# Cross-attention and spline FFN: q and k of two batches in split f32r, and the order of the seams between batches

## The edit

Four things change together. The q and k products of batches 2 and 3 are each three f32r products of high and low parts (`split_w` once, `split_ctx` for each batch, in the space of the probabilities' halves); batches 0 and 1 stay fp32. The four `xm` stages stand together behind the first down tile, and `gather_halves` behind them. The statistics of the next batch's x stand behind `split_x` in every batch (before: behind the softmax in batch 3 and behind the half splits in the others). The down products and tails of token tiles 1 to 3 are spread among the transposes, the projection and the q and k products, and the last normalisation stands behind `down_split`.

```diff
+WHOLE = 2
-            return zdbank if (b, t) == (B - 2, NT - 1) else obank[t]
+            return zdbank if t == NT - 1 and b < B - 1 else obank[t]
-        xn2, xn2T, xn2r, xm = xT, prob, xh, qk
+        xn2, xn2T, xn2r, xm = xT, prob, xh, prob
+        ch, cl = ph[:, 0:2], pl[:, 0:2]
...
             st.down_nodes()
+            st.split_w()
...
             st.project(b)
             if a is not None:
-                st.qk(a)
+                st.qk(a, 0)
+                if b:
+                    st.down_tail(b - 1, 2)
+                st.replicate(b)
+                st.qk(a, 1)
+                if b:
+                    st.down_tail(b - 1, 3)
...
                     st.softmax(a, t)
-                if a == B - 1:
-                    for t in range(NT):
-                        st.tile_stats(a, t)
...
-            if a == B - 1:
-                st.stats(a)
...
                 st.split_x(a)
+                for t in range(NT):
+                    st.tile_stats(a, t)
+                st.stats(a)
...
             st.half_split(b)
             st.down(b, 0, range(13, 16))
...
-            if not last:
+            if a is None:
                 st.down(b, 1, range(0, 16))
...
+            st.mean_shift(a)
+            for t in range(4):
+                st.xm(a, t)
+            st.gather_halves(b)
+            for t in range(4):
+                st.add_xm(a, t)
             st.down_split(b)
...
+            st.last_norm(a)
+            if a < B - 1:
+                st.split_ctx(a + 1)
+            for t in range(1, 3):
+                st.down(b, t, range(0, 16))
             for t in range(2):
-                st.down_tail(b, t)
...
+                st.norm_t(a, t)
+                st.cast_t(a, t)
+            if a < B - 1:
+                st.down(b, 3, range(0, 8))
+            else:
+                st.down_tail(b, 0)
+            for t in range(2, 4):
+                st.norm_t(a, t)
+                st.cast_t(a, t)
+            if a < B - 1:
+                st.down(b, 3, range(8, 16))
+                st.down_tail(b, 0)
+            st.down_tail(b, 1)
...
+                def split_w():
+                    act.wait_ge(s["wqk_in"], 2 * 16)
+                    nc.scalar.activation(wh[:], wqk[:], ACT.Copy).then_inc(s["w_hi"], 1)
+
+                def split_ctx(b):
+                    act.wait_ge(s["ctx_in"], 16 * (b + 1))
+                    act.wait_ge(s["xm_mm"], NT * b)
+                    for c in range(CTX // P):
+                        nc.scalar.activation(ch[:, c], ctxT[:, c], ACT.Copy).then_inc(s["ctx_hi"], 1)
...
+                        pool.wait_ge(s["ctx_hi"], CTX // P * (b - WHOLE) + c + 1)
+                        G.tensor_tensor(cl[:, c], ctxT[:, c], ch[:, c].bitcast(f32), ALU.subtract).then_inc(s["ctx_split"], 1)
...
+                            mm(abank[n][:], wh[:, n, c], ch[:, c], start=c == 0, stop=False)
+                            mm(abank[n][:], wl[:, n, c], ch[:, c], start=False, stop=False)
+                            last = mm(abank[n][:], wh[:, n, c], cl[:, c], start=False, stop=c == CTX // P - 1)
```

More of the change, by code:

```diff
@@ L252, in xattn_spline_ffn_kernel @@
         wqk = sb("wqk", [P, 2, CTX // P, DK], f32)
+        wh, wl = (sb(n, [P, 2, CTX // P, DK], f32r) for n in ("wh", "wl"))
         bqk = sb("bqk", [DK, 2], f32)
@@ L267, in xattn_spline_ffn_kernel @@
         ctxT = sb("ctxT", [P, CTX // P, TOK], f32)
-        qk = sb("qk", [P, 2, TOK], f32)
         x0 = sb("x0", [P, NT, HID], f32)
@@ L301, in xattn_spline_ffn_kernel @@
         win = sb("win", [P, 2, HID], f32, prep)
-        sb("pad5", [P, 2 * HID], f32, prep)
+        qk = sb("qk", [P, 2, TOK], f32, prep)
         win_h, win_hl = (sb(n, [P, 2, HID], bf16, prep) for n in ("win_h", "win_hl"))
@@ L353, in xattn_spline_ffn_kernel @@
             knot_in out_stored
-            consts_set warm_set gather_set win_hi win_split power_done node_mm node_hi node_done
+            consts_set warm_set gather_set w_hi w_split ctx_hi ctx_split win_hi win_split power_done node_mm node_hi node_done
             jump_sums jump_k2 jump_c jump_d jump_hi jump_split res_mm res_mul res_done
@@ L412, in attention_only @@
             st.split_x(0)
-            st.qk(0)
+            for n in range(2):
+                st.qk(0, n)
             st.node_weights(3)
@@ L446, in attention_only @@
             st.add_xm(0, 3)
+            st.last_norm(0)
             for r in range(11, 13):
@@ L558, in ffn @@
             st.down(b, 0, range(13, 16))
-            last = a == B - 1
-            if not last:
+            if a is None:
                 st.down(b, 1, range(0, 16))
[L562 to L573, removed]
-                st.down_split(b)
[L575 to L579, removed]
+                st.gather_halves(b)
+                st.down_split(b)
+                st.down(b, 2, range(0, 16))
@@ L580, in ffn @@
                 for t in range(2):
                     st.down_tail(b, t)
[L582 to L586, removed]
-                return
[L588 to L592, removed]
-            st.down_split(b)
[L594 to L597, removed]
@@ L598, in ffn @@
-            st.down(b, 2, range(0, 16))
-            for t in range(2):
-                st.down_tail(b, t)
[L601 to L612, removed]
@@ L613, in ffn @@
-            if a is not None:
-                st.cast_t(a, 3)
+                st.down(b, 3, range(0, 16))
+                for t in range(2, 4):
+                    st.down_tail(b, t)
+                return
+            st.mean_shift(a)
+            for t in range(4):
+                st.xm(a, t)
+            st.gather_halves(b)
+            for t in range(4):
+                st.add_xm(a, t)
+            st.down_split(b)
+            st.last_norm(a)
+            if a < B - 1:
+                st.split_ctx(a + 1)
@@ new lines, in ffn @@
+            for t in range(1, 3):
+                st.down(b, t, range(0, 16))
+            for t in range(2):
+                st.norm_t(a, t)
[4 more added lines that the diff above has]
+                st.down_tail(b, 0)
+            for t in range(2, 4):
+                st.norm_t(a, t)
[3 more added lines that the diff above has]
+                st.down_tail(b, 0)
@@ L672, in _ @@
                 if b < B - 2:
-                    sp.wait_ge(s["qk_mm"], 2 * b + 4)
+                    if b + 1 < WHOLE:
+                        sp.wait_ge(s["qk_mm"], 2 * b + 4)
+                    else:
+                        sp.wait_ge(s["ctx_split"], CTX // P * (b + 2 - WHOLE))
                     sp.dma_start(ctxT[:], d["ctxT"][b + 2]).then_inc(s["ctx_in"], 16)
@@ L692, in split_windows, with qk @@
                     nc.scalar.activation(win_h[:, a], win[:, a], ACT.Copy).then_inc(s["win_hi"], 1)
[L694 to L705, removed]
+                def split_w():
[6 more added lines that the diff above has]
+                        nc.scalar.activation(ch[:, c], ctxT[:, c], ACT.Copy).then_inc(s["ctx_hi"], 1)
+                def qk(b, n):
+                    act.wait_ge(s["qk_mm"], 2 * b + n + 1)
+                    if first(b):
+                        if n == 0:
+                            act.wait_ge(s["bqk_in"], 2 * 16)
+                        dst = qk_[:, n]
+                    else:
+                        dst = qkr[:, n, 0]
+                    nc.scalar.activation(dst, abank[n][:], ACT.Identity, bias=bqk[:, n:n + 1]).then_inc(s["qk_done"], 1)
                 def tile_stats(b, t):
@@ L786, in add_xm, with last_norm @@
                                          scale=rstd1[:, t:t + 1]).then_inc(s["xm_scaled"], 1)
+                def last_norm(b):
+                    pass
                 def cast_t(b, t):
@@ L861, in split_windows, with split_w, split_ctx, qk @@
                     V.scalar_tensor_tensor(win_hl[:, a], win_h[:, a], g_winlow, win[:, a], ALU.mult, ALU.add).then_inc(s["win_split"], 1)
-                def qk(b):
-                    if not first(b):
[L865 to L869, removed]
+                def split_w():
+                    pass
+                def split_ctx(b):
+                    pass
+                def qk(b, n):
+                    if not first(b):
+                        dve.wait_ge(s["qk_done"], 2 * b + n + 1)
+                        V.scalar_tensor_tensor(qkr[:, n, 1], abank[n][:], bqk[:, n:n + 1], qkr[:, n, 0].bitcast(f32), ALU.add, ALU.subtract).then_inc(s["qk_low"], 1)
                 def tile_stats(b, t):
@@ L979, in add_xm, with last_norm @@
                         normalise(b, t - 1)
-                    if t == NT - 1:
-                        normalise(b, t)
+                def last_norm(b):
+                    normalise(b, NT - 1)
                 def cast_t(b, t):
@@ L1051, in split_windows, with split_w, split_ctx, qk @@
                     pass
-                def qk(b):
-                    if not first(b):
-                        Stages.replicate(b - 1)
+                def split_w():
```

(34 more changed lines are left out.)

## The computation

```python
def attn(teacher_logits, teacher_features, Wq, bq, Wk, bk):   # xattn
    query = einsum('bnc,dc->bnd', teacher_features, Wq) + bq   # 4 batches, 512 tokens, c=256, d=128
    key = einsum('bnc,dc->bnd', teacher_features, Wk) + bk
    attention = softmax(einsum('bnd,bmd->bnm', query, key), axis=-1)
    return einsum('bln,bmn->blm', teacher_logits, attention)   # 512x512 by 512x512

x = x + attn(_layernorm(x), ctx_1024, Wq, bq, Wk, bk)
# FFN 512 -> 2048 -> 512; the three weights are Catmull-Rom splines of short control vectors
h = _layernorm(x)
x = x + einsum('bsi,hi->bsh', silu(h @ gate_w.T) * (h @ up_w.T), down_w)
```

## Baseline

| what | value |
|---|---|
| median of 3 runs | 265.21 us (264.01 to 266.26) |
| the profiled execution's own time | 266.26 us |
| its span | 264.5 us |
| TensorE busy | 247.9 us (94%) |
| VectorE, ScalarE, GpSimd busy | 190.4, 122.2, 116.1 us |
| TensorE busy from 72 to 120 us, and from 126 to 173 us | 48.00 of 48.00 us, 47.00 of 47.00 us |
| batch 2's energy to the first transpose (in the FFN of batch 1) | 133.05 to 140.93 us |
| batch 3's energy to the first transpose (in the FFN of batch 2) | 186.16 to 195.20 us |
| last basis product, then 19 down products, then the first xm product, FFN of batch 1 | 150.08, 151.10, 153.30 us |
| one xm stage of twelve products | 106.60 to 109.32 us |
| granted TensorE clock, 60 us to the end | 1.00 |

### Profiler output for the unedited kernel

How to read it: one execution, slowest core, us unless ns; L and a number is a source line. 1 busy time by engine, 2 the same in 40 slices (tenths; PEclk the granted TensorE clock), 3 DMA queues, 4 the chain that set the end, 5 groups by cost and what they waited for, 6 DMA issues and landing times.

```text
span 264.5 us, 3755 instructions
## 1 busy us (share of the span) xinstructions
PE 247.9 (94%) x1400; PEld 171.2 (65%) x1400; DVE 190.4 (72%) x344; ACT 122.2 (46%) x216; POOL 116.1 (44%) x134
## 2 busy tenths in 40 slices
PE   7879749999899999999999999999989999899995
PEld 2323136865386768894867688948756788586684
DVE  0698996598878795966777968667989667475433
ACT  3026543324479671324696712246957322364320
POOL 0495718176465741220657512206558022077800
PEclk9977956999999999999999999999999999999999
DMA  7899208000360000013900000137000001020004
GB/s 195 296 421 417 85 4 285 33 0 2 125 273 0 2 0 5 0 61 120 377 0 0 2 0 0 52 130 297 1 2 0 2 0 62 18 82 0 1 2 159
DMA packets 7362, 23.22 MB, mean 88 GB/s; under 512 B 1200, under 2 KB 2480, under 8 KB 5936
## 3 DMA queue, kind: packets, MB, share of 16 engines
q1 hardware_dynamic: 7344, 22.98, 22.9%
HBM read 18.78 MB, written 4.19 MB: 87 GB/s over the span
## 4 chain that ended last, share of the span: by engine, by line
PE 75%; DVE 14%; ACT 4%; DMA 2%; issue 2%; POOL 1%; SPq 1%; DVEq 0%; POOLq 0%
PE bank L1374 11%; PE bank L1419 11%; PE bank L1377 11%; PE bank L1212 6%; PE bank L1391 5%; PE bank L1321 5%; PE bank L1322 5%; PE bank L1326 5%; DVE prod L915 4%; PE bank L1277 3%; PE bank L1426 3%; DMA power<-in_g_power 2%; PE bank L1233 2%; DVE nmax L892 2%; ACT prob L790 1%
## 5 line engine op out<-in xcount | busy, mean ns | idle before, releaser
L1161 POOL TENSOR_TENSOR ih<-inter,ones 128x512 fp32r<-128x512 f32 x64 | 64.8, 1042 | 58.7 <-DVE inter L1004 58.7
L1004 DVE TENSOR_TENSOR inter<-inter,bank 128x512 f32<-128x512 f32 x64 | 43.7, 686 | 15.1 <-ACT inter L814 15.1
L814 ACT ACTIVATE inter<-bank 128x512 f32<-128x512 f32 x64 | 37.9, 598 | 22.4 <-PE bank L1377 22.2
L1419 PEld LDWEIGHTS bank<-d_r,ih 128*128 128x128 f32 x256 | 31.0, 191 | 8.5 <-issue 4.2
L1419 PE MATMUL bank<-d_r,ih 128*128 128x192 f32 x256 | 32.3, 276 | 0.0
L785 ACT ACTIVATE qk<-bank,nmr,rstd 128x512 f32<-128x512 f32 x16 | 12.5, 780 | 35.1 <-PE bank L1326 23.9
L1374 PE MATMUL bank<-xh,gate_r 128*128 128x512 f32 x64 | 27.0, 422 | 0.1
L1374 PE MATMUL bank<-xh,up_r 128*128 128x512 f32 x64 | 25.4, 398 | 0.9 <-DVE inter L1004 0.9
L1377 PE MATMUL bank<-zg,up_v 102*128 102x512 f32 x64 | 25.6, 399 | 0.0
L1321 PE MATMUL bank<-ph,xh 128*128 128x512 f32 x64 | 25.2, 394 | 0.0
L1377 PE MATMUL bank<-zg,gate_v 102*128 102x512 f32 x64 | 25.2, 393 | 0.0
(11 more groups left out here) (107 smaller groups left out, 441.3 us busy)
## 6 DMA issues: line engine op xcount, KB each, us to landing
x<-in_x SPq DMA_DIRECT2D x4, 1024.0 KB, 5.0
xT<-in_xT SPq DMA_DIRECT2D x4, 1024.0 KB, 7.2
out<-x SPq DMA_DIRECT2D x16, 256.0 KB, 2.1
ctxT<-in_ctxT SPq DMA_DIRECT2D x4, 512.0 KB, 6.2
rd<-in_d_r SPq DMA_DIRECT2D x2, 768.0 KB, 7.0
knots<-in_d_knot SPq DMA_DIRECT2D x1, 1280.0 KB, 12.4
d_coef<-in_d_coef SPq DMA_DIRECT2D x1, 1024.0 KB, 16.4
d_pt<-in_d_node SPq DMA_DIRECT2D x1, 1024.0 KB, 16.9
```

The costliest lines, as they stand in the source:

```text
L814: nc.scalar.activation(inter[:, m], gbank[m % 2][:], ACT.Silu).then_inc(s["silu_done"], 1)
L1004: V.tensor_tensor(inter[:, m], inter[:, m], ubank[m % 2][:], ALU.mult).then_inc(s["mult_done"], 1)
L1161: G.tensor_tensor(ih[:, m], inter[:, m], ones[:, 0].broadcast_to([P, TOK]), ALU.mult).then_inc(s["ih_done"], 1)
L1419: mm(in_blocks(out_bank(b, t)[:], i // CLS), ih[:, m, t * P:(t + 1) * P], d_r[:, i], start=m == 0, stop=False, skip_group_check=True)
```

## Expected

From the first gate product on, TensorE was taken to bound the kernel. Removed 1.3 + 0.8 + 0.7 + 1.1 = 3.9 us, given back 1.4 us: 2.5 us off 265.2, so 262.7 us, range 261.2 to 264.4 us.

## Timing with the edit

The edit hardly moved the run time (-0.46%).

The change made the kernel faster by half a per cent: 264.40 us median (262.51 to 265.08, 20 runs) against 265.37 us before (263.38 to 266.84, 20 runs), a ratio of 0.9954 with a 95% interval of 0.9932 to 0.9976, so about 1.2 us off. The prediction was 262.7 us.

The account below looks back on a forecast made before the run.

Parts of the forecast that it names:

- splitting weights and contexts: Splits for the f32r q and k products: run on ScalarE and GpSimd while these idle, costing nothing.
- q and k as split products: q and k of batches 2 and 3: twelve f32r records replace four fp32 ones, 0.67 us saved a batch, 1.3 us together.
- The attention products wait for the scale: Three seams: products start 1.85 us earlier, the scale follows late; about 0.5 us lost in each, 1.4 us given back.
- The transposes are covered by only 0.2 us: Strongest way to slower: VectorE's longer line makes TensorE wait for transposes; 1.5 us more slip per seam gives about 267 us.
- The middle seams: Before the projection: spread tails cover TensorE's 0.4 us waits for ScalarE copies, 0.8 us; in all 0.6 us off each stretch.
- The bn_stats out of batch 3's softmax: Batch 2's FFN: four bn_stats, 2.38 us ahead of the softmax scaling, leave the chain, saving 1.1 us.
- The last seam: Before the projection: one tail of 0.7 us now stands in TensorE's wait of about 1.1 us, saving 0.7 us.

## Looking back

### Why the forecast of 2.5 us came true only by half

The forecast was a sum of 3.9 us removed (cheaper q and k, seam waits covered by the spread tails, bn_stats out of the softmax) less 1.4 us given back (attention products that wait for the scale), 262.7 us. Measured: 264.40 us against 265.37 us. A stretch below runs from the first gate product of one FFN to that of the next; the two middle ones, the FFNs of batches 0 and 1, end in the seams in which a context is split.

**The main cause: the context's split was priced at nothing, and it cost more than the split products gained.** The step that failed is the sentence that splitting weights and contexts falls on ScalarE and GpSimd while they idle and costs nothing. GpSimd was idle, but its 128x512 subtraction of fp32 tensors starts 0.07 us before VectorE's last normalisation of the seam, and that `tensor_scalar` then takes 1.50 us in place of 0.55. TensorE has only 3.55 us of down products to cover the line, so it waits: 0.92 us in each of the two seams in which a context is split. The cheaper q and k are worth 0.7 us there. That is why the two middle stretches got longer, where 0.6 us less was forecast for each. With GpSimd's subtraction held back until that normalisation was done, the kernel took 262.23 us (ratio to before 0.9877 against 0.9954 for the change), and each middle stretch was 0.90 to 0.95 us shorter. With the same subtraction added to the last seam, which had none, that seam lost 0.96 us in the same way.

The Trainium skill, in SBUF — State Buffer, section "Who interferes with whom", states that GpSimd's SBUF ports are VectorE's second pair, that a `tensor_scalar` can run in a mode that uses both pairs, and that whichever of the two then begins first keeps the shared pair for its whole instruction while the other blocks. The trace agrees: GpSimd's first subtraction begins first, at 165.47 us, and takes 1.28 us, and VectorE's record, 0.95 us longer than its twins, ends 0.28 us after it. The second subtraction, begun while VectorE's record still ran, takes 1.45 us, where the two take 1.28 and 1.29 us when they are held back. What happens when VectorE begins first and a subtraction comes in the middle of that one instruction, no run shows: the subtraction that was held back starts only after the normalisation has ended.

**q and k as split products.** Right: forecast 0.67 us a batch. With the later subtraction the second stretch is 52.48 us, and with fp32 products in the same order and no splits, hence no collision, it is 53.17 us: 0.69 us. With these fp32 products the second stretch is as long as before the change to 0.05 us, though the attention products lose 0.49 us in it. So the rest of the new order, the spread tails above all, wins some 0.44 us there, by difference, for which 0.4 us was forecast.

**The attention products wait for the scale.** Right: forecast 0.5 us a seam, since the statistics come earlier by less than the products do and the scale follows them late. In the FFN of batch 1 the four products took 11.37 us for 10.88 us of work.

**The transposes are covered by only 0.2 us.** This place was named as the strongest way to slower. The place was right and the reason was not: it was to be VectorE's longer line, and with GpSimd's subtraction held back that line stays covered (0.55 us normalisation, transposes 3.55 us after the down products). The cover was over-sized: a record 0.95 us longer made the transposes 0.92 us later, so 0.03 us were spare and not 0.2 us.

**The middle seams.** The forecast of 0.6 us off in each was nearly met where the subtraction is held back: these stretches are then 0.47 and 0.64 us shorter than before. With the change as it is they are 0.43 and 0.31 us longer.

**The bn_stats out of batch 3's softmax.** The size was right, forecast 1.1 us, measured 1.17 us: from energy to first transpose 7.87 us after, 9.04 us before. The reasoning did not say that this hangs on the gather (the products that take the half splits back into the down tiles' low-rank input). With the statistics moved alone in the kernel before, the time was 265.49 us, ratio 1.0001, because VectorE then reached the half splits late and the gather came 1.8 us later after the first attention product. The four attention products in front of the gather are what hides this.

**The last seam.** Undersized: forecast 0.7 us, for one tail that now stands in a wait of 1.1 us ahead of the projection. The wait was about 1.5 us by the starts (the sixteen transposes, 1.58 us of work, took 3.12 us from 222.63 us), and two tails of 0.7 us each now stand among and behind the transposes. From the down products to the projection it took 8.09 us before (217.66 to 225.75) and 6.93 us after (216.06 to 222.99), 1.16 us less.

The sum of the last long stretch (52.05 us before, 50.05 us after): -1.17 (softmax), -1.16 (transposes and projection), +0.43 (attention products and gather, 11.87 us before and 12.30 us after), -0.09 from the gate to the energy products and -0.01 between transposes and attention products, -2.00 us in all, against a forecast of -1.3 us. That this stretch won 0.7 us more than forecast is luck for the total: the middle ones missed by 1.0 and 0.9 us.

### What to carry to other kernels

Work given to an engine "while it idles" is not free if it slows an instruction of another engine on the critical path: before placing a GpSimd operation on large SBUF tensors, look at what VectorE runs in the same microsecond and whether TensorE waits for that instruction. One wait that lets the instruction on the critical path start first can be worth more than the arithmetic that was saved: here one line was worth 1.85 us by the two stretches, and the split products it serves about 1.4 us. And when a cover is counted as 0.2 us, every new neighbour of that chain has to be priced, and parts of an order that depend on each other (here statistics and gather) are best priced together.

### What the runs showed of the hardware that was not expected

The instruction that lost is drawn with its early start and a longer duration, not with a wait in front: 1.49 to 1.50 us in each of the seams with a subtraction (two after the change, three with the added one), 0.51 to 0.55 us elsewhere. The list of waits put it down to "DVE xT" and never named GpSimd; only the duration of one record against that of its twins, in the timeline of both engines, gave it away.

VectorE's casts are slowed by the same neighbour:

```profile
167.64 1.50 DVE L992 CAST xh<-prob 128x512 fp32r<-128x512 f32 x1 [1.38 <-ACT prob L793]
```

With the subtraction held back, the first of four casts began at 167.64 us, while GpSimd was at its second half (two in 2.52 us from 166.34 us), and took 1.50 us of the four's 2.67 us; two casts without such a neighbour take 0.92 us together. It cost nothing that the stretches show, since TensorE needed only ScalarE's copies at that point.
